# Rows loaded at once in a fused graph-attention and feed-forward kernel

## The diff under test

The four row tiles come in one transfer (8 KB per partition) where there were two of 4 KB. VectorE marks each tile right behind its search. The copy of the second turned tile is made in two halves, and the first two composing steps wait only for the first half. The products on the idle tile between the composing steps go, the 56 at the start write another bank, and the two first opened sums stand ahead of the turning.

```diff
-XT = 2
+XT = 4
 XPARTS = NT // XT
...
             def compose(m):
 
                 pe.wait_ge(onehot_ready, m + 1)
-                pe.wait_ge(onehot_T_ready, OT)
+                pe.wait_ge(onehot_T_ready, OT if m < NT // 2 else OT + 1)
...
-            WARM_BETWEEN = [0, 12, 6, 0]
-
             pe.wait_ge(idle_set, 1)
-            keep_warm(56, bank[2])
-            pe.wait_ge(idents_ready, 2)
-            turn(0)
-            keep_warm(10, bank[2])
-            turn(1)
-
+            keep_warm(56, bank[3])
             pe.wait_ge(consts_set, 7)
             pe.wait_ge(b1_loaded, 16)
             open_sums(0)
+            open_sums(1)
+            pe.wait_ge(idents_ready, 2)
+            turn(0)
+            keep_warm(10, bank[3])
+            turn(1)
             for m in range(NT):
                 compose(m)
-                keep_warm(WARM_BETWEEN[m], bank[2])
-            open_sums(1)
...
-            for t in range(OT):
+
+            def copy_turned(t, m0, m1):
+
                 act.wait_ge(onehot_turned, t + 1)
-                A.copy(onehot_T[:, :, t * P:(t + 1) * P],
-                       onehot_ps[t][:, :].bitcast(BF16)[:, 0:N].rearrange("p (m c) -> p m c", m=NT)).then_inc(onehot_T_ready, 1)
+                A.copy(onehot_T[:, m0:m1, t * P:(t + 1) * P],
+                       onehot_ps[t][:, :].bitcast(BF16)[:, m0 * P:m1 * P].rearrange("p (m c) -> p m c", m=m1 - m0)).then_inc(onehot_T_ready, 1)
+
+            copy_turned(0, 0, NT)
+            copy_turned(1, 0, NT // 2)
+            copy_turned(1, NT // 2, NT)
...
-            for t in range(OT):
+            for t in range(NT):
                 find_tops(t)
-                mark_tops(t)
-            for t in range(OT, NT):
-                find_tops(t)
-            for t in range(OT, NT):
                 mark_tops(t)
```

## The program it belongs to

```python
def gat_layer(x, adj, W, a_self, a_neigh, b):
    feat = jnp.einsum('nf,hfo->hno', x, W)
    ...
    e = e + MASK_VAL * (1.0 - adj)[None, :, :]      # MASK_VAL = -1e10
    alpha = jax.nn.softmax(e, axis=-1)
    out = jnp.einsum('hnm,hmo->hno', alpha, feat) + b[:, None, :]
    ...
    return jax.nn.elu(out)
...
x = x + per_graph(ctx_512, _layernorm(x))           # two gat_layers, adj = normalised x
x = x + _L0_ffn_ref(_layernorm(x), w_gating, w_linear)   # gelu(x Wg) * (x Wu), then W_linear, in fp8
```

## Where the time went without the edit

| | before |
|---|---|
| median of 3 runs | 56.75 us (56.45 to 57.15) |
| the profiled execution | 56.79 us |
| its span, slowest core (core 6) | 55.0 us |
| spans of the 8 cores | 53.4 to 55.0 us |
| granted clock | 1.000 (one core 0.996) |
| TensorE busy | 47.7 us, 87% |
| VectorE busy | 38.4 us, 70% |
| ScalarE busy | 32.1 us, 58% |
| read from HBM | 15.24 MB |

### One profiled run, no edit

How to read it: one execution, slowest core, us unless ns; L and a number is a source line. 1 busy time by engine, 2 the same in 40 slices (tenths; PEclk the granted TensorE clock), 3 DMA queues, 4 the chain that set the end, 5 groups by cost and what they waited for, 6 DMA issues and landing times.

```text
span 55.0 us, 1123 instructions; the slowest of 8 cores (53.4 to 55.0 us)
## 1 busy us (share of the span) xinstructions
PE 47.7 (87%) x406; PEld 38.8 (71%) x406; DVE 38.4 (70%) x102; ACT 32.1 (58%) x63; POOL 11.5 (21%) x30
## 2 busy tenths in 40 slices
PE   2999998999999995998974999999999977948920
PEld 2999966958475682885564998888889847826700
DVE  0702979369129549919954598999999999994770
ACT  0902762040279886421781499999999999940310
POOL 3400019995000000040034997000000000000000
DMA  0289999999999999999999999999999999996005
GB/s 0 61 322 209 244 296 290 292 237 103 73 89 91 85 83 75 91 89 83 83 88 89 84 88 81 83 88 94 85 79 83 75 85 104 83 87 175 14 16 174
DMA packets 3319, 6.40 MB, mean 116 GB/s; under 512 B 369, under 2 KB 1521, under 8 KB 3186
## 3 DMA queue, kind: packets, MB, share of 16 engines
q0 software_dynamic: 2160, 3.15, 70.5%
q1 hardware_dynamic: 1152, 3.18, 19.8%
q10 hardware_dynamic: 2, 0.00, 0.0%
HBM read 15.24 MB, written 0.52 MB: 287 GB/s over the span
## 4 chain that ended last, share of the span: by engine, by line
DMA 40%; PE 28%; DVE 17%; POOL 6%; ACT 3%; issue 2%; SPq 0%; DVEq 0%
DMA f_w_linear<-wl 33%; DMA s_x_t<-x 8%; PE f_bank L314 7%; PE f_bank L299 4%; PE f_bank L306 4%; PE f_bank L274 3%; PE f_bank L259 3%; PE f_bank L376 3%; POOL f_w_linear L235 3%; DVE f_top L496 2%; DVE f_x L538 2%; DVE f_x_less L535 2%; DVE f_bn L543 2%; DVE f_xq L552 2%; POOL f_rms L246 2%
## 5 line engine op out<-in xcount | busy, mean ns | idle before, releaser
L342 PE MATMUL f_bank<-f_x_T,f_w_gating 128*128 128x256 fp8e4 (+1 forms) x160 | 14.4, 251 | 0.0
L342 PEld LDWEIGHTS f_bank<-f_x_T,f_w_gating 128*128 128x128 fp8e4 x160 | 13.0, 98 | 1.3
L376 PE MATMUL f_bank<-f_w_linear,f_acts 128*128 128x256 fp8e4 x64 | 7.7, 273 | 1.6 <-DMA f_w_linear<-wl 1.6
L254 PE MATMUL f_bank<-f_idle 128*128 128x128 bf16 x84 | 7.6, 270 | 1.1 <-DVE f_idle L489 1.1
L376 PEld LDWEIGHTS f_bank<-f_w_linear,f_acts 128*128 128x128 fp8e4 x64 | 5.9, 98 | 3.2 <-DMA f_w_linear<-wl 2.6
L254 PEld LDWEIGHTS f_bank<-f_idle 128*128 128x128 bf16 x84 | 7.2, 126 | 1.1 <-DVE f_idle L489 1.1
L314 PE MATMUL f_bank<-s_W,f_h_T 128*128 128x256 f32 x32 | 7.7, 390 | 0.0
L314 PEld LDWEIGHTS f_bank<-s_W,f_h_T 128*128 128x128 f32 x32 | 5.6, 189 | 1.6 <-DVE f_h_T L528 0.5
L235 POOL DMA_DIRECT2D f_w_gating<-wg x8 | 4.4, 590 | 6.1 <-DMA s_x_t<-x 6.1
L486 DVE SCALAR_TENSOR_TENSOR f_seen<-f_w_gating,f_seen 128x512 uint32<-128x512 uint32 x8 | 5.5, 684 | 0.0
L451 ACT ACTIVATE f_gelu<-f_gate 128x512 bf16<-128x512 bf16 x8 | 5.0, 630 | 0.3
(11 more groups left out here) (91 smaller groups left out, 59.2 us busy)
## 6 DMA issues: line engine op xcount, KB each, us to landing
f_w_gating<-wg POOLq DMA_DIRECT2D x8, 256.0 KB, 17.7
s_x_t<-x SPq DMA_DIRECT2D x2, 512.0 KB, 5.4
s_W<-W SPq DMA_DIRECT2D x1, 1024.0 KB, 11.4
s_first<-first SPq DMA_DIRECT2D x1, 546.0 KB, 8.2
f_w_linear<-wl POOLq DMA_DIRECT2D x2, 256.0 KB, 22.3
out<-f_e SPq DMA_DIRECT2D x4, 128.0 KB, 2.1
f_w_linear<-wl POOLq DMA_DIRECT2D x3, 128.0 KB, 17.3
f_w_linear<-wl POOLq DMA_DIRECT2D x2, 64.0 KB, 18.2
```

The lines of the kernel that those rows point to most:

```text
L254: pe.matmul(free_bank[:, 0:P], idle[:, :], idle[:, :], start=True, stop=True)
L342: mm = pe.matmul(dst[j % 2][:, i * OWN + r0:i * OWN + r1], w[:, g, k, i * P:(i + 1) * P], x_T[:, k, r0:r1], start=(k == 0), stop=(k == KD ...
L376: mm = pe.matmul(y_ps[c0 // HALF * OT + t], acts8[:, k, t * P:(t + 1) * P], w8_linear[:, c0 // HALF, k, :], start=(k == 0), stop=(k == HB ...
```

## Measured

New time over old: 1.039, so slower.

| | before | after |
|---|---|---|
| median | 56.75 us (56.45 to 57.15) | 59.11 us (58.74 to 59.38) |
| ratio to before | | 1.039, 95% interval 1.034 to 1.044 |
| profiled execution | 56.79 us | 58.74 us |
| its span, slowest core | 55.0 us (core 6) | 56.9 us (core 4) |
| cores whose mean granted clock is 0.97 or less | 0 of 8 | 5 of 8 |

The account below looks back on a forecast made before the run. Weight transfers were taken to set the end. Compute's +0.5 us would be taken up by idle time near the end, and earlier weight issue gain 0.2 us: net -0.2 us, 56.5 us, range 55.6 to 57.5 us.

Parts of the forecast that it names:

- What bounds the kernel: Weight transfers set the end; VectorE idle 0.79 us and TensorE 1.07 and 0.44 us near the end absorb added compute.
- Rows all in by 7.5 us: Start of the compute chain: the one load lands at 7.5 us, where the second load landed at 7.80 us.
- Four searches and marks in 4.7 us: VectorE after the rows land: four searches and markings take 4.7 us, last mark at 12.2 us instead of 10.07 us.
- The end of the last step at 12.6 us: Last composing step adds 0.4 us after the last mark, ending at 12.6 us, 1.0 us later than before.
- Sum for compute +0.5 us: Compute chain: last composing step 1.0 us later, about 0.5 us given back by the opened sum that leaves.
- The opened sum that left its place: Opened sum behind the last composing step moves away, giving back about 0.5 us, estimated from its 0.7 us.
- the way to the other side: TensorE idles between 8 and 12 us, clock falls, fp32 products run at half speed: 58.6 us; slower by over 2%, 0.19.
- Weights 0.3 us earlier: Weights issued once all rows are in, 8.07 us before, perhaps 0.3 us earlier; counted as 0.2 us gained.

## Afterwards

### Why the prediction was wrong

The forecast was 56.5 us and no change beyond 2%; the kernel took 59.11 us, 3.9% more.

**Main cause.** The one load of all rows leaves TensorE without work between its opening products and the first turning. On five of eight cores its granted clock falls to half, and composing products run at half speed: sixteen of them took 3.57 us and not 1.91 us on the slowest core. Twenty more products on the idle tile in that gap brought the kernel to 57.17 us, ratio 1.007, so about 1.8 us of the 2.2 us loss is this gap; with the two loads put back and all else as changed it took 56.68 us, ratio 0.994, and every core kept its clock in the profiled execution.

**What bounds the kernel: right for the core it was read from, not for all.** The forecast said that the weight transfers set the end and that compute had 0.79 us of slack on VectorE, with 1.07 and 0.44 us on TensorE, read from the slowest core (the two last are idle times of its weight loads; its products stood for 0.79 and 0.16 us). That core had slack: its products with ctx start 2.3 us later in the kernel after (12.17 to 14.49 us), and its last instruction of VectorE only 1.2 us later (53.51 to 54.69 us). But on core 0 before, TensorE waited only 0.16 us for w_linear at the end, so compute already set its end. There the last quantising step moved from 45.51 to 47.73 us (+2.22 us), and the last instruction of VectorE from 52.87 to 55.10 us (+2.23 us): nothing was absorbed. The wait on core 0 before:

```profile
50.95 0.33 PEld L376 LDWEIGHTS f_bank<-f_w_linear,f_acts 128*128 128x128 fp8e4 x4 [0.16 <-DMA f_w_linear<-wl]
```

**Rows all in by 7.5 us: right on the slowest core, too early for another.** The search began at 7.47 us on the core that ended last. By core it began between 6.52 and 8.37 us, and the core with 8.37 us was the second slowest, at 56.6 us.

**Four searches and marks in 4.7 us: right.** They run at 1.13 us a tile, 4.6 us in all, and the last mark came at 12.06 us on the slowest core where 12.2 us was forecast. The end of the last step at 12.6 us was right only at full clock. With the gap filled, a core whose rows came at 7.37 us ended it at 12.63 us; on the slowest core of the kernel after it ended at 15.0 us.

**Sum for compute +0.5 us: the step that failed.** It priced every TensorE term at full speed. At the clock as it fell the products with ctx started 2.3 and 2.7 us later than before on the two slowest cores. At full speed the sum was near: with the gap filled they started at 12.86 us on the core with rows at 7.37 us, 0.7 us later than the 12.17 us on the slowest core before. The opened sum that left its place gave back 0.3 us there and not 0.5 us (0.23 us between the last step and these products, 0.56 us before). The fall stood in the forecast as the way to the other side, at 58.6 us, which is near the measured 59.11 us. That the number is near is in part luck, as its reason was half wrong. It named the fillers that had gone, the products on the idle tile between the composing steps; with them put back the kernel took 60.42 us, and the clock still fell on four cores. It placed the idle stretches among the steps, and they lay ahead of the first turning. It put the loss on the fp32 products behind, and the composing products bore it: the fp32 products with ctx took 2.25 us and not 1.97 us on the slowest core. The gap ahead of the turning, 1.41 us of idle behind 1.12 us of the small opened sums on the slowest core, could be read beforehand. Rows at 7.5 us plus a search and a mark (0.69 and 0.49 us) is 8.7 us, and the opening products end at 6.65 us on the slowest core before:

```profile
1.08 5.57 PE L254 MATMUL f_bank<-f_idle 128*128 128x128 bf16 x56 [1.08 <-DVE f_idle L489]
```

**Weights 0.3 us earlier: right in size, of no use.** They were issued at 7.74 us on the slowest core after and at 8.07 us on the slowest before, but transfers were no longer what ends last: 12% of the chain against 40%.

**The rest of the change: a gain not forecast as such.** Alone, the one load made the kernel 8.9% slower (61.44 us). Marks behind each search, no fillers, the sums moved ahead and the copy in halves together took back about half of that. Fillers and an opened sum at half clock stood on the path there (12 fillers in 1.49 us); the four parts were not timed one by one. With two loads the same parts gain 0.6%.

The Trainium skill, TensorE: Matmul & The Clock Gate, Part 1: The HAM clock gate, says that "the default state is throttled, and activity releases the throttle", with effective clocks of 1.2 and 2.4 GHz. By that rule a forecast has to ask what TensorE does ahead of every stretch that it prices at full speed. This case's traces agree with the two levels: the sixteen composing products took 1.91 us at a granted clock of 1.00 and 3.57 us at 0.50, a ratio of 1.87. They agree on the start too: with 28 products at the start of the program these took 3.17 us (113 ns each), and twenty of the same products later on took 1.29 us (65 ns each).

What stays open: which cores lose the clock. In the kernel after the five that lost it had idled for 0.93 to 1.69 us ahead of the first turning, the three that kept it for 1.03 us at most. With the gap filled, one core lost it after an idle stretch of 0.96 us and another kept it after 1.69 us; before the change one core kept it after 1.59 us. The length of one gap alone doesn't tell it.

### What to carry to other kernels

When a change moves the arrival of data, write down what TensorE does in each microsecond until then; the gap may cost the stages behind it more than the wait itself (here about 1.8 us of 2.2 us). Products that only keep the clock belong where the engine has nothing to do (ahead of a load's landing), not between steps whose inputs are ready: twenty ahead of the first turning gave 59.11 to 57.17 us, 18 between the steps 59.11 to 60.42 us. Read the slack behind a change on every core and not on the slowest alone, since the next slowest may be bound by something else.

### What the runs showed of the hardware

- One transfer of 1 MB in pieces of 8 KB per partition landed 6.6 us after its issue on the slowest core; the two of half the size had a median of 5.6 us on the same core before. The one load did not bring the last row in much sooner: GpSimd, which waits for it, issued the first weights at 7.74 us against 8.35 us. It brought the first row 2.3 us later (search at 7.47 us against 5.21 us).
- A granted clock of 1.00 in the profile need not mean full speed. With 28 opening products eight composing products took 1.89 us on a core with 1.00 in the row; they took 1.03 us before. The duration of a known product is the surer sign. The Trainium skill, TensorE: Matmul & The Clock Gate, Seeing it yourself, warns that the trace's clock events have been seen to be unreliable on trn2; this trace agrees.
- Half speed came and went within one kernel at different times on each core, with the same program on all: 0.50 from 8.7 to 15.5 us on one, from 10.0 to 13.4 us on another, 1.00 throughout on a third.
